# Cross-attention layers: the row shift as four stacked rows moved by DMA in place of selector matmuls, and clip with mask in one VectorE instruction

**Profiler page.** The page is one execution under the profiler, slowest core; times in us unless marked ns, Lnnn a source line. Parts: engine busy times, 40 slices in busy tenths (PEclk is TensorE's granted clock), DMA queues, the critical chain, the costliest instruction groups (busy, mean ns, idle before and its releaser), DMA issues.

```text
span 3154.9 us, 64464 instructions
## 1 busy us (share of the span) xinstructions
PE 2821.8 (89%) x20232; PEld 2180.5 (69%) x20232; DVE 2009.6 (64%) x4414; ACT 1268.7 (40%) x2724; POOL 1037.1 (33%) x1173
## 2 busy tenths in 40 slices
PE   2899998999999957999999995899999999999998
PEld 2677777777777746776777764676676766767665
DVE  4656666566566526777777775566666665666665
ACT  1333333333333313333343432355554555554554
POOL 2234334334343244444444441122222222222221
PEclk8999999999999979999999998899999999999999
DMA  5554544544545217777777773455444555444552
GB/s 142 109 102 99 108 92 107 104 98 102 97 98 110 56 48 149 163 160 163 160 159 166 159 156 93 85 103 99 98 91 90 99 98 102 87 94 95 100 100 52
DMA packets 351646, 346.31 MB, mean 110 GB/s; under 512 B 119944, under 2 KB 328992, under 8 KB 351456
## 3 DMA queue, kind: packets, MB, share of 16 engines
q1 hardware_dynamic: 318576, 251.58, 43.3%
q0 software_dynamic: 30192, 92.05, 10.4%
q10 hardware_dynamic: 2816, 1.89, 0.2%
HBM read 219.55 MB, written 124.78 MB: 109 GB/s over the span
## 4 chain that ended last, share of the span: by engine, by line
PE 71%; DVE 13%; issue 8%; DMA 3%; ACT 2%; SPq 2%; POOL 1%; DVEq 0%; ACTq 0%; POOLq 0%
PE score L1099 24%; PE dense L1099 19%; PE work L1099 15%; PE o_ps L1099 9%; DVE top L857 6%; DVE qhl L832 2%; DMA k_stack<-k_d 2%; PE work L1111 1%; PE dense L1333 1%; SPq L417 1%; DVE score L879 1%; PE work L1225 1%; DVE xn L824 1%; ACT probs L660 1%; ACT att_n L720 1%
## 5 line engine op out<-in xcount | busy, mean ns | idle before, releaser
L660 ACT ACTIVATE probs<-score 120x512 f32<-120x512 f32 (+1 forms) x1024 | 601.6, 599 | 807.9 <-PE score L1099 799.6
L857 DVE TENSOR_REDUCE top<-score 128x4 f32<-128x480 f32 (+1 forms) x1024 | 660.6, 669 | 396.3 <-PE score L1099 387.8
L1099 PE MATMUL score<-k_stack,q_stack 96*128 96x240 f32 (+1 forms) x1536 | 485.4, 390 | 31.7 <-DVE top L857 20.8
L1099 PE MATMUL dense<-parts_w,turned_parts 128*128 128x512 f32 (+1 forms) x1920 | 496.0, 378 | 0.5 <-DVE att L901 0.5
L1099 PE MATMUL score<-q_stack,k_stack 96*120 96x256 f32 (+1 forms) x2048 | 443.6, 304 | 2.1 <-DMA q_stack<-shift_t 1.0
L1099 PEld LDWEIGHTS score<-q_stack,k_stack 96*120 96x120 f32 (+1 forms) x2048 | 319.3, 186 | 141.7 <-issue 78.6
L879 DVE TENSOR_SCALAR score<-score 120x512 f32<-120x512 f32 x256 | 175.5, 697 | 328.3 <-PE score L1099 328.2
L1099 PEld LDWEIGHTS score<-k_stack,q_stack 96*128 96x128 f32 x1536 | 297.8, 195 | 108.1 <-DVE top L857 63.8
L1099 PEld LDWEIGHTS dense<-parts_w,turned_parts 128*128 128x128 f32 x1920 | 327.0, 190 | 57.9 <-issue 13.0
L1099 PE MATMUL dense<-turned_parts,parts_w 128*128 128x256 f32 x2304 | 314.3, 287 | 7.5 <-POOL turned_parts L511 7.5
L1099 PEld LDWEIGHTS dense<-turned_parts,parts_w 128*128 128x128 f32 x2304 | 294.1, 192 | 9.8 <-issue 4.2
(11 more groups left out here) (161 smaller groups left out, 4521.4 us busy)
## 6 DMA issues: line engine op xcount, KB each, us to landing
q_stack<-q_d SPq DMA_DIRECT2D x576, 128.0 KB, 4.7
q_d<-qhl SPq DMA_DIRECT2D x192, 256.0 KB, 2.2
k_stack<-k_d SPq DMA_DIRECT2D x192, 128.0 KB, 7.2
k_stack<-k_d SPq DMA_DIRECT2D x384, 60.0 KB, 5.8
x_d<-y SPq DMA_DIRECT2D x64, 256.0 KB, 2.2
x_in<-x_d POOLq DMA_DIRECT2D x64, 256.0 KB, 5.7
x_res<-x_d POOLq DMA_DIRECT2D x64, 256.0 KB, 4.5
k_d<-khl SPq DMA_DIRECT2D x64, 256.0 KB, 2.3
```

What stands on the lines that cost most here:

```text
L660: act.activation(probs[0:KQ[L], u % NPR, :], score[0:KQ[L], u % 2, :], ACT.Exp, scale=SCALE)\
L857: dve.tensor_reduce(top[:, t, heads * j:heads * (j + 1)], score[:, u % 2, 0:heads * keys].rearrange("p (h k) -> p h k", h=heads), AX.X, AL ...
L1099: return pe.matmul(dst, lhs, rhs, start=start, stop=stop, skip_group_check=True)
```

**Timings so far.**

| | before |
|---|---|
| median of 3 runs | 3159.67 us (3156.82 to 3160.73) |
| span of the profiled execution | 3154.9 us (no other time of it is listed) |
| PE (TensorE) busy, whole span | 2821.8 us (89%) |
| DVE (VectorE) busy | 2009.6 us (64%) |
| ACT (ScalarE) busy | 1268.7 us (40%) |
| stretch 100 to 1180 us, in layer 0: PE, DVE busy; DMA share; granted clock | 955.44, 650.40 of 1080 us; 0.46; 0.98 |
| stretch 1290 to 1850 us, in layer 1 | 529.65, 427.84 of 560 us; 0.76; 1.00 |
| stretch 2050 to 3000 us, in layer 2 | 916.50, 600.58 of 950 us; 0.51; 1.00 |

**Reference program.**

```python
# first cross-attention
scores = jnp.einsum('bhqd,bhkd->bhqk', q, k) * scale
scores = jnp.clip(scores, -100.0, 100.0)
scores = jnp.where(mask == 0, -jnp.inf, scores)
attn = jax.nn.softmax(scores, axis=-1)
...
# second cross-attention
logits = jnp.einsum('bhqd,bhkd->bhqk', q, k) / jnp.sqrt(jnp.asarray(dh, q.dtype))
neg = (1.0 - mask.astype(q.dtype)) * -1000000000.0
logits = logits + neg[:, None, :, :]
attn = jax.nn.softmax(logits, axis=-1)
attn = attn * group_prob[:, None, :, :]
```

**Modification.** In layers 0 and 1 the shift becomes what it is in layer 2: `move_shifts` runs in every layer, `stacked` contracts over 100 rows, and `shifted`, the selector `sel` and its load are gone. PE now waits for `shift_moved` before the first unit. In layer 0 the stacked matmuls give shifted scores at once, and `clip` becomes one VectorE instruction that takes the larger of score and a floor, then the smaller of that and the mask, and writes to the SBUF tile of the probabilities, where the exponential works in place; the mask matmul of layer 0 is gone, and a score bank comes free after `clip`. Layer 1 keeps its mask matmul. In layer 0 three halves of the recurrent gates run before the first unit in place of one, and the first gate's tanh comes before the exponentials. The one-time memsets that set the key side of the extra rows move from the end of layer 0 to the start. The diff, without the lines that drop `sel` and `raw_made` and that set the counts of semaphores:

```diff
@@ -28,6 +28,9 @@
+FLOOR = 20.0 / SCALE
 MASKED = 998244352.0 / SCALE
@@ -366,7 +367,6 @@
         rounds = [[], [], []]
-        rounds[0].append(([(0, H * P, io["sel"])], (sel[:].rearrange("p h k -> p (h k)"), None, H * P)))
         for lo in (0, 4):
@@ -436,8 +436,8 @@
                         store_parts(L, n, part, qhl, ready, q_d[L], S)
-                if L == 2 and m is not None:
-                    move_shifts(2, slot, m)
+                if m is not None:
+                    move_shifts(L, slot, m)
                 if n is not None:
@@ -586,7 +586,10 @@
-                    pool.wait_ge(scores_made.sem, scores_made.at(L, n - 1))
+                    if L == 0:
+                        pool.wait_ge(clipped.sem, clipped.at(0, n - 1))
+                    else:
+                        pool.wait_ge(scores_made.sem, scores_made.at(1, n - 1))
                     pool.sem_inc(passed, 1)
@@ -653,12 +656,16 @@
             def exponential(L, m, u):
+                at = probs[0:KQ[L], u % NPR, :]
+                if L == 0:
+                    act.wait_ge(clipped.sem, clipped.at(0, m, u + 1))
+                    act.activation(at, at, ACT.Exp, scale=SCALE).then_inc(probs_ready.sem, 1)
+                    return
                 act.wait_ge(scores_made.sem, scores_made.at(L, m, u + 1))
                 if u >= NPR:
                     act.wait_ge(pv_made.sem, pv_made.at(L, m, u - NPR + 1))
-                act.activation(probs[0:KQ[L], u % NPR, :], score[0:KQ[L], u % 2, :], ACT.Exp, scale=SCALE)\
-                    .then_inc(probs_ready.sem, 1)
+                act.activation(at, score[0:KQ[L], u % 2, :], ACT.Exp, scale=SCALE).then_inc(probs_ready.sem, 1)
@@ -669,8 +676,7 @@
                 act.wait_ge(shift_t_made.sem, shift_t_made.at(L, m))
-                if L == 2:
-                    act.wait_ge(shift_moved.sem, shift_moved.at(L, m - 1))
+                act.wait_ge(shift_moved.sem, shift_moved.at(L, m - 1))
                 act.activation(shift_t[0:2 * H, :], work[0:2 * H, 1, 0:S], ACT.Copy).then_inc(shift_t_ready.sem, 1)
@@ -689,14 +695,16 @@
                     shifts_turned(L, m)
+                if r is not None:
+                    gate(r, 0)
                 for u in range(8):
                     if m is not None:
                         exponential(L, m, u)
                     if u == 0 and L == 1 and p is not None:
                         act.wait_ge(pre_h.sem, pre_h.at(1, p))
                         act.activation(hx_in[:], hx_in[:], ACT.Tanh).then_inc(tanh_h.sem, 1)
-                    if u in (1, 3, 5) and r is not None:
-                        gate(r, u // 2)
+                    if u in (1, 3) and r is not None:
+                        gate(r, u // 2 + 1)
                     if u == 1 and l is not None:
@@ -776,8 +784,12 @@
             dve.memset(vx[:], 0.0).then_inc(zeroed, 1)
-            dve.memset(shift_t[:].bitcast(F32), 0.0).then_inc(zeroed, 1)
-            dve.wait_ge(zeroed, 4)
+            dve.wait_ge(zeroed, 3)
+            dve.memset(k_stack[STACK:STACK + 2, :, :, 0, :].bitcast(F32), 1.0).then_inc(shift_rows_set, 1)
+            dve.memset(k_stack[STACK:SHIFTED, :, :, 1, :].bitcast(F32), 1.0).then_inc(shift_rows_set, 1)
+            dve.wait_ge(shift_rows_set, 2)
+            dve.memset(k_stack[STACK:STACK + 2, :, :, 1, :].bitcast(F32), 0.0).then_inc(const_ready, 1)
             dve.memset(vx[:, :, :, :, HD:HD + 1], 1.0).then_inc(const_ready, 1)
@@ -862,7 +874,7 @@
                 if L == 0:
-                    link(dve.tensor_scalar(top2[:], top[:], -1.0, CLIP, ALU.mult, ALU.min))
+                    link(dve.tensor_scalar(top2[:], top[:], -1.0, FLOOR, ALU.mult, ALU.min))
                     dve.wait_ge(dve_chain, chain.at())
@@ -875,9 +887,15 @@
             def clip(m, u):
-                dve.wait_ge(raw_made.sem, raw_made.at(0, m, u + 1))
-                dve.tensor_scalar(score[0:S2, u % 2, :], score[0:S2, u % 2, :], CLIP, -CLIP,
-                                  ALU.min, ALU.max).then_inc(clipped.sem, 1)
+                dve.wait_ge(scores_made.sem, scores_made.at(0, m, u + 1))
+                if u == 0:
+                    dve.wait_ge(mask_k_ready.sem, mask_k_ready.at(0, m))
+                if u >= NPR:
+                    dve.wait_ge(pv_made.sem, pv_made.at(0, m, u - NPR + 1))
+                dve.scalar_tensor_tensor(probs[0:S2, u % NPR, :].rearrange("p (a q) -> p a q", a=2),
+                                         score[0:S2, u % 2, :].rearrange("p (a q) -> p a q", a=2), FLOOR - CLIP,
+                                         mask_k[0:S2, :].unsqueeze(1).to_broadcast([S2, 2, S]),
+                                         ALU.max, ALU.min).then_inc(clipped.sem, 1)
@@ -1070,12 +1088,6 @@
                 if L == 0:
-                    dve.memset(k_stack[STACK:STACK + 2, :, :, 0, :].bitcast(F32), 1.0).then_inc(shift_rows_set, 1)
-                    dve.memset(k_stack[STACK:SHIFTED, :, :, 1, :].bitcast(F32), 1.0).then_inc(shift_rows_set, 1)
-                    dve.wait_ge(shift_rows_set, 2)
-                    dve.memset(k_stack[STACK:STACK + 2, :, :, 1, :].bitcast(F32), 0.0).then_inc(shift_rows_set, 1)
                     dve.wait_ge(later_in, 16 * len(later))
@@ -1195,7 +1207,8 @@
                 if u < 2:
-                    pe.wait_ge(probs_ready.sem, probs_ready.at(L, m - 1, NU[L] - 1 + u))
+                    read = clipped if L == 0 else probs_ready
+                    pe.wait_ge(read.sem, read.at(L, m - 1, NU[L] - 1 + u))
                 else:
@@ -1233,24 +1246,15 @@
                 j, kt = unit(L, u)
-                depth = SHIFTED if L == 2 else STACK
                 for par in range(2):
                     ins = mm(score[0:kq, u % 2, par * S:(par + 1) * S],
-                             k_stack[0:depth, slot, j, par, kt * P:kt * P + kq], q_stack[0:depth, slot, j, :],
-                             start=par == 0, stop=L == 2)
+                             k_stack[0:SHIFTED, slot, j, par, kt * P:kt * P + kq], q_stack[0:SHIFTED, slot, j, :],
+                             start=par == 0, stop=L != 1)
                 return ins
             def masked(u):
                 return mm(score[0:S2, u % 2, :].rearrange("p (a q) -> p a q", a=2), identb[0:S2, 0:S2],
-                          mask_k[0:S2, :].unsqueeze(1).to_broadcast([S2, 2, S]), start=False, stop=False)
-            def shifted(u):
-                j, _ = unit(0, u)
-                for par in range(2):
-                    ins = mm(score[0:S2, u % 2, par * S:(par + 1) * S], sel[:, 2 * j + par, 0:S2], shift_t[:],
-                             start=False, stop=par == 1)
-                return ins
+                          mask_k[0:S2, :].unsqueeze(1).to_broadcast([S2, 2, S]), start=False, stop=True)
@@ -1286,30 +1290,19 @@
                     return
-                if L < 2:
-                    pe.wait_ge(shift_t_ready.sem, shift_t_ready.at(L, m))
-                else:
-                    pe.wait_ge(shift_moved.sem, shift_moved.at(2, m))
+                pe.wait_ge(shift_moved.sem, shift_moved.at(L, m))
                 pe.wait_ge(tops_read.sem, tops_read.at(L, m))
-                if L < 2:
+                if L == 1:
                     pe.wait_ge(mask_k_ready.sem, mask_k_ready.at(L, m))
                 pe.wait_ge(att_t_ready.sem, att_t_ready.at(L, m - 1))
                 for u in range(NU[L]):
-                    if L == 0:
-                        pe.wait_ge(clipped.sem, clipped.at(0, m, u + 1))
-                        masked(u)
-                        shifted(u).then_inc(scores_made.sem, 1)
-                        if 1 <= u < NU[0] - 1:
-                            pe.wait_ge(probs_ready.sem, probs_ready.at(0, m, u))
-                            stacked(0, slot, u + 1).then_inc(raw_made.sem, 1)
-                    else:
-                        if u >= 2:
-                            pe.wait_ge(probs_ready.sem, probs_ready.at(L, m, u - 1))
-                        ins = stacked(L, slot, u)
-                        if L == 1:
-                            masked(u)
-                            ins = shifted(u)
-                        ins.then_inc(scores_made.sem, 1)
+                    if u >= 2:
+                        read = clipped if L == 0 else probs_ready
+                        pe.wait_ge(read.sem, read.at(L, m, u - 1))
+                    ins = stacked(L, slot, u)
+                    if L == 1:
+                        ins = masked(u)
+                    ins.then_inc(scores_made.sem, 1)
                     between(u)
@@ -1399,19 +1392,16 @@
                     shifts(L, m, n)
-                if L == 0 and m is not None:
-                    pe.wait_ge(tops_read.sem, tops_read.at(0, m))
-                    stacked(0, slot, 0).then_inc(raw_made.sem, 1)
-                    stacked(0, slot, 1).then_inc(raw_made.sem, 1)
                 if n is not None:
                     vals(L, n)
                 if r is not None:
```

(14 more changed lines are left out.)

**Predicted.** The prediction took PE to bound both layers, with a serial turn in each step and VectorE becoming layer 0's limit. It summed 3159.7 - 43 + 67 = 3184 us, expected between 3095 and 3240 us.

**Effect.** The edit cost 2.5% of the run time.

The changed kernel takes 3236.51 us (median of 4 runs, 3232.22 to 3240.87) against 3160.2 us before on the same chip: a ratio of 1.0247, 95% interval [1.0232, 1.0261], so 2.5% slower. The profiled execution's span is 3230.5 us, 75.6 us more than before.

A forecast was written before the change was run, and what follows sets the result against it.

The forecast's parts named there:

- Slower, because layer 1 has nothing to cover the moves: Layer 1: only 1.12 us of value projection covers the 4.1 us from copy to first stacked matmul; PE stands about 3.5 us.
- The selector matmuls taken out of layer 1 win 2.2 us per step back: Layer 1: four selector matmuls per unit removed, estimated at 0.28 us per unit, 2.2 us per step of PE work.
- 0.8 us per step for stack loads held back by the moves in their queue: Layer 1: moves sit ahead of key stores and stack loads, 2.5 us later each step; 0.8 us added.
- 43 us won by layer 0 (38 us) and the start (5 us): Layer 0 keeps 1.2 of 3.6 us per step as VectorE becomes the limit, 38 us; start saves 5 us.
- The price put on the selector's load: Start of the kernel: dropping the selector's load was to win 5 us.
- loads term: Layer 1: 0.8 us added per step for key stores and stack loads queued behind the moves.
- the 67 us forecast for 32 steps: Layer 1: 2.1 us slower per step, 1.3 us from PE's wait less saved matmuls plus 0.8 us for loads.

**Why the prediction was right in direction and too small.**

The prediction was 3184 us, 24 us more than before; measured were 3236.51 us, 76 us more. The main cause of the slowdown: in layer 1 TensorE (PE) stands still for about 3.8 us in every step until four small DMAs have put the shift into the stack, and comes out of it at half clock. With layer 1's part of the change undone, and layer 0's kept, the kernel took 3102.78 us against 3151.76 us before (ratio 0.9846); with both the ratio is 1.0247. Layer 1's part therefore costs 4.0% (about 126 us, as its step grew by 4.08 us 31 times), and the rest of the change wins 1.5%.

- **Slower, because layer 1 has nothing to cover the moves: right.** The prediction put PE's wait at 3.5 us per step, from four serial issues of 0.635 us and a landing, less the work that covers it. Measured, the first unit comes 5.26 us after the transpose in place of 1.20, 4.06 us later; two of the four issues put on another queue cut PE's wait from 3.8 to 2.56 us. The Trainium skill, "DMA: Bandwidth & Descriptors", section "Rules for kernel authors", says that spreading DMAs over issuing engines brings no bandwidth and only saves sequencer issue time. The saved issue time shows here, 1.24 us by two issues fewer in series; bandwidth was not tested.
- **The selector matmuls taken out of layer 1 win 2.2 us per step back: the step that failed.** The prediction set this against the wait and put nothing for the clock. Measured, the term came to nothing: from its first unit behind the wait to the next step's first scores (`tops`) PE took 13.08 us, before 12.96 us, with 16 matmuls fewer. Part of the reason is in the granted clock: 2.4 GHz before the wait, 1.2 GHz in its course and for the first 4.5 us of the loop. With matmuls of no use in the gap the granted clock of layer 1 went from 0.89 to 1.00 and the kernel from a ratio of 1.0247 to 1.0122, though the first unit came no earlier. The mean of this loop over layer 1's steps was 12.98 us before, 12.95 us in the changed kernel and 11.77 us with the gap filled. So two things made up the miss: at the full clock the matmuls are worth 1.2 us and not 2.2, and the low clock takes those 1.2 us away. Of the first, a wait of 0.29 us per step for an exponential is a part that the trace shows; the rest is open. With the wait there and the selector matmuls kept, the step was 28.97 us in place of 23.08, so wait and low clock together cost 5.89 us, of which taking the matmuls out gave 1.82 back. This term is 2.2 us x 31 = 68 us of the missed time. The Trainium skill, "TensorE: Matmul & The Clock Gate", section "HAM oscillation — how this bites in real kernels", describes a loop whose wait for a DMA throttles the clock anew in every tile; the trace agrees, layer 1 at 0.89 against 1.00.
- **0.8 us per step for stack loads held back by the moves in their queue: the mechanism is real, but it adds nothing here.** In the changed kernel PE waits for no stack load in 1300 to 1850 us, in layer 1. With the same moves issued and not waited for, and the selector matmuls kept, the step became 29.33 us, with 4.7 us of waits for stack loads; with the moves behind the loads in the queue it was 23.08 us. With the moves ahead and waited for it was 28.97 us, and the waits for stack loads were gone. So the two delays run side by side and the longer counts, where the prediction added them up. Why the loads were late by more than the 2.74 us that the moves hold the queue isn't settled: the clock was down there too (0.91), and the stack and input loads took longer to land (6.4 and 7.4 us at the median against 5.3 and 3.6 us in the changed kernel).
- **43 us won by layer 0 (38 us) and the start (5 us): near the measured 51 us (the span's 75.6 less the 126.6 of layer 1), but by luck, as two misses cancel.** Layer 0's step fell by 2.21 us, not 1.2; VectorE does limit it more (PE's wait for the maxima's VectorE work rose from 27.4 to 40.4 us in 300 to 900 us), but not as hard as forecast. The start won no 5 us but lost 10.5 us by the fourth step. The price put on the selector's load fits: in four runs with the rest of layer 0's change that loaded it again (and cleared `shift_t`) the first copy into `shift_t` came at 77.7 to 80.3 us, in three without it at 73.7 to 75.1. But before the change it came at 70.85 us; the three memsets of 3.5 us each that moved to the start are the likely reason, not tried separately. And the first two steps have no recurrent gates to cover the moves: PE waits 5.7 us for them in 70 to 165 us, and its mean clock in 70 to 160 us is 0.77 (before, 1.00 in 70 to 155).

The sum for layer 1: 4.06 us in place of 3.5 (+17 us over 31 steps), no win from matmuls (+68), no loads term (-25), on the 67 us forecast for 32 steps, give 127 us; measured 126.6 us.

**What to carry to other kernels.**

A DMA between two dependent pieces of TensorE work costs its serial issue plus its landing, here 4.8 us from the start of the copy to the first matmul for 32 KB; it pays where other matmuls cover it (layer 0, three gate halves) and did not where none were left. Price the clock that such a wait leaves as well as the wait: here the low clock behind it cost 1.18 us per step, as much as the 16 matmuls taken out were worth at the full clock, and filling the wait with matmuls of no use gave that back. In a queue that also feeds the next step, a small transfer that nobody waits for can cost as much as one that is waited for (29.33 and 28.97 us per step, one execution each): put it behind the loads.

**What the runs showed that was not expected.**

- Matmuls whose result nobody uses made the changed kernel faster: a ratio of 1.0122 to the time before against 1.0247, with the clock in layer 1 at 1.00 in place of 0.89.
- Four moves of 8 KB that nobody waits for, issued ahead of the stores and loads in their queue, took layer 1's step from 23.08 to 29.33 us; behind them they cost nothing (23.08 us).
- A shorter wait did not save the clock: with 2.56 us of waiting per step it was 0.91 in layer 1, hardly better than 0.89 with 3.8 us.
